# A graph layer on one core: the weights applied to h ahead of the product with adj, and more slots for the narrow column group

## What was changed

- After the LayerNorm, each block of eight tiles of h is turned (`turn`), and multiplied by W1 and W2 in one go (`weigh`). ScalarE copies h W2 to `g_sb`, VectorE adds the bias to h W1 and leaves the sum in `out_sb`. This goes on between the first group's loads. The LayerNorm runs in five parts in place of two.
- TensorE's weights for adj are then tiles of `g_sb`. After a group, VectorE scales the accumulator, and TensorE turns it back (`flip`) so that nodes lie on partitions; VectorE adds `out_sb`, takes the relu and adds x. The last block goes in two halves: `out_sb` is put into the bank ahead (`preload_self`) and the turned sums are accumulated on it.
- The four slots become one buffer; the last group uses it as nine slots of four narrow tiles, its loads bring four tiles (1808 KB) up to row block 5, then two, and one at the very end.
- The weights, bias, neighbor counts and the remainder rows of adj are loaded from ScalarE's queue. The last store is issued from SyncE as one DMA with the remainder rows in it.

The longer stretches that the change takes out stand in the kernel above and are left out of the diff.

```diff
+LAST_STEPS = (4, 4, 4, 4, 4, 4, 2, 2, 2, 1)
...
-            step = STEP if g < G - 1 else (2 if m < FULL else 1)
+            step = RUN if g < G - 1 else LAST_STEPS[m]
             LOADS += [(g, m, i, min(n, i + step)) for i in range(0, n, step)]
     FIRST_LOAD = [[ld[0] for ld in LOADS].index(g) for g in range(G)]
...
+    NARROW0 = FIRST_LOAD[G - 1]
+    def slot(n):
+        if n < NARROW0:
+            return n % WIDE_SLOTS, n % WIDE_SLOTS * RUN * WIDE, n // WIDE_SLOTS
+        k = n - NARROW0
+        return k % NARROW_SLOTS, k % NARROW_SLOTS * RUN * NARROW, k // NARROW_SLOTS
+    def loads_before(n):
+        if n < NARROW0:
+            return n - WIDE_SLOTS + 1
+        if n - NARROW0 >= NARROW_SLOTS:
+            return n - NARROW_SLOTS + 1
+        end = slot(n)[1] + RUN * NARROW - 1
+        return max(k for k in range(NARROW0) if k % WIDE_SLOTS <= end // (RUN * WIDE) and
+                   k % WIDE_SLOTS >= slot(n)[1] // (RUN * WIDE)) + 1
+    TURN_AFTER = {(0, 3): 1, (0, 7): 2, (0, 13): 3, (0, 21): 4}
+    WEIGH_AFTER = {(0, 5): 1, (0, 11): 2, (0, 19): 3, (0, 27): 4}
+    SPREAD_AFTER = {(0, 31 + b): b for b in range(BANKS)}
+    REM_AFTER = {(0, 37): 0, (1, 11): 1, (2, 3): 2}
+    FLIP_AFTER = {(1, 7): 0, (1, 9): 1, (2, 7): 2, (2, 11): 3}
+    PRELOAD_AFTER = (2, 23)
...
+        h_pairs = [sb(f"h_pairs{i}", [LANES, BT, F]) for i in range(2)]
+        ht = [sb(f"ht{i}", [LANES, BLOCK]) for i in range(2)]
+        ht_rows = sb("ht_rows", [LANES, BLOCK])
+        rnn_bc = sb("rnn_bc", [LANES, BANKS, RUN, LANES])
+        sums = [sb(f"sums{i}", [LANES, RUN, LANES]) for i in range(2)]
...
+        def half_runs(v, k):
+            return v[:, BT * LAST:TILES, :].rearrange("p (s k i) f -> p k s (i f)", s=2, k=2)[:, k, :, :]
+        def half_sides(k):
+            return y[k][:, 0:BLOCK // 2].rearrange("p (s j) -> p s j", s=2)
...
+            sp.dma_start(flat(x_sb[0:LAST_LANES, RUN * FULL:TILES, :]), runs(x[TAIL0:N, :], RUN)
+                         ).then_inc(x_loaded[1], 16)
+            for n in range(1, len(LOADS)):
                 load(n)
-                if n in (FIRST_LOAD[1] - 2, FIRST_LOAD[2] - 2):
-                    load_rem(LOADS[n][0] + 1)
             sp.wait_ge(out_ready, BANKS)
...
+            def load_small():
+                for s in range(2):
+                    for k in range(2):
+                        act.dma_start(w_both[s * F:(s + 1) * F, k * F:(k + 1) * F], fc_t[k * F:(k + 1) * F, :]
+                                      ).then_inc(weights_loaded, 16)
+                act.dma_start(bias[:], fc_b.rearrange("(a f) -> a f", a=1).to_broadcast([LANES, F])
+                              ).then_inc(bias_loaded, 16)
+                act.wait_ge(nn_cleared, 1)
+                act.dma_start(nn[0:2 * BANKS - 1, :], num_neighbors[0:TAIL0].rearrange("(m n) -> m n", n=BLOCK)
+                              ).then_inc(nn_loaded, 16)
+                act.dma_start(nn[2 * BANKS - 1:2 * BANKS, 0:LAST_W],
+                              num_neighbors[TAIL0:N].rearrange("(m n) -> m n", m=1)).then_inc(nn_loaded, 16)
+                load_rem(0)
...
+                if b < LAST:
+                    nc.scalar.activation(ht[b % 2][:], turned[:], ACT.Copy).then_inc(turned_copied, 1)
+                else:
+                    nc.scalar.activation(tile_major(ht_rows[HALF:LANES, :]),
+                                         turned[HALF:LANES, :].rearrange("k (i p) -> k i p", i=RUN), ACT.Copy)
+                    nc.scalar.activation(ht[b % 2][:], turned[:], ACT.Copy).then_inc(turned_copied, 1)
+            def copy_g(b):
+                act.wait_ge(weighed, b + 1)
+                for s in range(2):
+                    t0 = BT * b + RUN * s
+                    nc.scalar.activation(g_sb[:, t0:t0 + RUN, :],
+                                         y[s][:].rearrange("p (i k) -> p i k", i=RUN)[:, :, F:2 * F],
+                                         ACT.Copy).then_inc(g_copied, 1)
...
+            load_small()
+            for b in range(BANKS):
+                ln_square(b)
+                ln_std(b)
+                if b == 0:
+                    copy_turned(0)
                 else:
...
+                    copy_g(b - 1)
+                    copy_turned(b)
+            copy_g(LAST)
             for b in range(BANKS):
-                copy_turned(b)
                 copy_spread(b)
...
+            load_rem(1)
+            store(0)
+            load_rem(2)
+            store(1)
+            store(2)
...
+            def add_bias(b):
+                if b == 0:
+                    dve.wait_ge(bias_loaded, 16)
+                for s in range(2):
+                    t0 = BT * b + RUN * s
+                    dve.wait_ge(g_copied, 2 * b + s + 1)
+                    nc.vector.tensor_tensor(out_sb[:, t0:t0 + RUN, :],
+                                            y[s][:].rearrange("p (i k) -> p i k", i=RUN)[:, :, 0:F],
+                                            bias[:].unsqueeze(1).to_broadcast([LANES, RUN, F]),
+                                            ALU.add).then_inc(self_copied, 1)
...
-                nc.vector.tensor_tensor(sums[b % 2][:], acc[b][:], rnn_bc[:, b, :], ALU.mult).then_inc(scaled, 1)
+                    dve.wait_ge(flipped, b - 1)
+                nc.vector.tensor_tensor(sums[b % 2][:, i0:i1, :], tile_major(acc[b][:])[:, i0:i1, :],
+                                        rnn_bc[:, b, i0:i1, :], ALU.mult).then_inc(scaled, 1)
 
             def finish(b):
...
+                t0, t1 = BT * b, BT * (b + 1)
+                dve.wait_ge(flipped, b + 1)
+                nc.vector.tensor_tensor(out_sb[:, t0:t1, :], y[b % 2][:].rearrange("p (t f) -> p t f", f=F),
+                                        out_sb[:, t0:t1, :], ALU.add).then_inc(summed, 1)
+                dve.wait_ge(summed, b + 1)
+                nc.vector.scalar_tensor_tensor(out_sb[:, t0:t1, :], out_sb[:, t0:t1, :], 0.0, x_sb[:, t0:t1, :],
+                                               ALU.max, ALU.add).then_inc(out_ready, 1)
+            def finish_last():
+                for k in range(2):
+                    dve.wait_ge(flipped, LAST + k + 1)
+                    done = nc.vector.scalar_tensor_tensor(half_runs(out_sb, k), half_sides(k), 0.0,
+                                                          half_runs(x_sb, k), ALU.max, ALU.add)
+                done.then_inc(out_ready, 1)
...
+            def weigh(b):
+                pe.wait_ge(turned_copied, b + 1)
+                if b:
+                    pe.wait_ge(self_copied, 2 * b)
+                for i in range(RUN):
+                    for s in range(2):
+                        k = slice(s * F, (s + 1) * F)
+                        c = i * LANES
+                        apart = b == LAST and s == 1
+                        last = nc.tensor.matmul(y[s][:, c:c + (F if apart else 2 * F)], ht[b % 2][k, c:c + LANES],
+                                                w_both[k, 0:F if apart else 2 * F], start=True, stop=True)
+                        if apart:
+                            h = ht_rows[k, REM0 - TAIL0:LAST_W]
+                            if i < TAIL_RUN:
+                                h = ht_rows[k, i:REM0 - TAIL0:TAIL_RUN]
+                            rows = h.shape[1]
+                            last = nc.tensor.matmul(y[s][0:rows, c + F:c + 2 * F], h, w_both[k, F:2 * F],
+                                                    start=True, stop=True)
+                last.then_inc(weighed, 1)
...
+                        last = nc.tensor.matmul(acc[b][s * HALF:(s + 1) * HALF, 0:width], g_sb[:, t, :],
+                                                raw[:, c + c0:c + c0 + width], start=t == 0, stop=t == CH - 1,
+                                                tile_position=(0, s * HALF))
...
+            def flip(b):
+                pe.wait_ge(scaled, b + 1)
+                if b < 2:
+                    pe.wait_ge(spread_copied, BANKS)
+                else:
+                    pe.wait_ge(out_ready, b - 1)
                 for i in range(RUN):
...
+                    last = nc.tensor.transpose(y[b % 2][:].rearrange("p (s i f) -> p i s f", s=2, i=RUN)[:, i, :, :],
+                                               sums[b % 2][:, i, :], ident[:])
+                last.then_inc(flipped, 1)
+            def preload_self():
+                pe.wait_ge(out_ready, LAST)
+                for k in range(2):
+                    nc.tensor.matmul(half_sides(k), ident[:], half_runs(out_sb, k), start=True, stop=False)
+            def flip_last():
+                for k in range(2):
+                    pe.wait_ge(scaled, LAST + k + 1)
+                    for i in range(2):
+                        last = nc.tensor.matmul(half_sides(k)[:, :, i * F:(i + 1) * F],
+                                                sums[LAST % 2][:, 2 * k + i, :], ident[:], start=False, stop=i == 1)
+                    last.then_inc(flipped, 1)
```

(220 more changed lines are left out.)

158 lines of the change are left out of this document (50 added, 108 removed).

## What the kernel has to compute

```python
h = jnp.maximum(_layernorm(x, axis=-1), 0.0)      # x: 5000 x 64, float32
neighbors = adj @ h                               # adj: 5000 x 5000, float32, 100 MB
neighbors = neighbors / (num_neighbors[:, None] + 1e-7)
out = jnp.concatenate([h, neighbors], axis=-1) @ fc_w.T + fc_b   # fc_w: 64 x 128
return x + jax.nn.relu(out)
```

## The kernel as it stood

| | us |
|---|---|
| median of 3 runs | 265.1 |
| lowest, highest | 264.61, 266.35 |
| the profiled execution's own time | 265.31 |
| its span | 263.5 |
| TensorE (PE) busy | 220.4 |
| VectorE (DVE) busy | 27.2 |
| ScalarE (ACT) busy | 10.4 |

### One profiled run, no edit

How to read it: one execution, slowest core, us unless ns; L and a number is a source line. 1 busy time by engine, 2 the same in 40 slices (tenths; PEclk the granted TensorE clock), 3 DMA queues, 4 the chain that set the end, 5 groups by cost and what they waited for, 6 DMA issues and landing times.

```text
span 263.5 us, 2207 instructions
## 1 busy us (share of the span) xinstructions
PE 220.4 (84%) x1020; PEld 83.7 (32%) x1020; DVE 27.2 (10%) x42; ACT 10.4 (4%) x16; POOL 0.7 (0%) x6
## 2 busy tenths in 40 slices
PE   0086789689999899849999999965998999999783
PEld 0021223223333232213442344311222446555232
DVE  5236930000000000100010000100000101010002
ACT  3002000010110110000000000000000000000000
POOL 1000000000000000000000000000000000000000
PEclk9999599999999799979976999999599999999998
DMA  7999999999999999999999999999999698999961
GB/s 279 400 421 416 368 463 410 423 448 403 468 405 448 428 374 431 430 438 428 438 428 445 413 433 438 409 443 443 421 403 412 233 350 298 332 374 386 339 250 35
DMA packets 9022, 102.78 MB, mean 390 GB/s; under 512 B 1172, under 2 KB 3733, under 8 KB 6438
## 3 DMA queue, kind: packets, MB, share of 16 engines
q1 hardware_dynamic: 7670, 101.37, 93.5%
q10 hardware_dynamic: 1344, 1.28, 1.4%
HBM read 101.37 MB, written 1.28 MB: 390 GB/s over the span
## 4 chain that ended last, share of the span: by engine, by line
DMA 49%; PE 44%; SPq 5%; issue 0%; DVE 0%; DVEq 0%
DMA raw<-adj_group 49%; PE acc L354 35%; PE y L413 4%; PE y L394 2%; PE y L399 2%; SPq L180 2%; SPq L162 2%; PE acc L364 1%; SPq L189 0%; SPq L188 0%; SPq L171 0%; DVE sums L321 0%; SPq L177 0%; SPq L190 0%; SPq L174 0%
## 5 line engine op out<-in xcount | busy, mean ns | idle before, releaser
L354 PE MATMUL acc<-raw,h_sb 128*64 128x512 f32 (+1 forms) x780 | 187.8, 625 | 38.9 <-DMA raw<-adj_group 38.8
L354 PEld LDWEIGHTS acc<-raw,h_sb 128*64 128x64 f32 x780 | 61.6, 145 | 156.8 <-issue 112.2
L321 DVE TENSOR_TENSOR sums<-acc,rnn_bc 128x512 f32<-128x512 f32 x5 | 3.3, 687 | 141.6 <-PE acc L354 141.6
L327 DVE SCALAR_TENSOR_TENSOR out_sb<-y,x_sb 128x256 f32<-128x256 f32 x10 | 3.8, 420 | 77.1 <-PE y L413 77.1
L413 PEld LDWEIGHTS y<-w_nbr,sums 64*128 64x128 f32 x80 | 9.7, 316 | 4.9 <-issue 3.2
L413 PE MATMUL y<-w_nbr,sums 64*128 64x64 f32 x80 | 10.5, 398 | 0.8 <-DVE sums L321 0.8
L394 PE MATMUL y<-bias_run,ones 1*128 1x256 f32 x20 | 5.6, 400 | 0.0
L399 PE MATMUL y<-w_self,ht 64*128 64x64 f32 x80 | 5.5, 278 | 0.0
L225 ACT ACTIVATE ht<-turned 128x512 f32<-128x512 f32 x5 | 3.0, 597 | 63.7 <-PE turned L375 63.7
L399 PEld LDWEIGHTS y<-w_self,ht 64*128 64x128 f32 x80 | 4.9, 187 | 1.7 <-issue 1.7
L384 PE MATMUL y<-rnn,pick 10*64 10x512 f32 x20 | 5.4, 613 | 0.0
(11 more groups left out here) (23 smaller groups left out, 10.0 us busy)
## 6 DMA issues: line engine op xcount, KB each, us to landing
raw<-adj_group SPq DMA_DIRECT2D x18, 4096.0 KB, 30.5
raw<-adj_group SPq DMA_DIRECT2D x18, 904.0 KB, 7.2
raw<-adj_group SPq DMA_DIRECT2D x2, 3072.0 KB, 30.2
raw<-adj_group SPq DMA_DIRECT2D x3, 452.0 KB, 4.7
out<-out_sb ACTq DMA_DIRECT2D x2, 512.0 KB, 22.5
x_sb<-x SPq DMA_DIRECT2D x1, 896.0 KB
x_sb<-x SPq DMA_DIRECT2D x2, 128.0 KB, 2.1
adj_rem<-adj_group SPq DMA_DIRECT2D x2, 64.0 KB
```

The source lines that it names most:

```text
L321: nc.vector.tensor_tensor(sums[b % 2][:], acc[b][:], rnn_bc[:, b, :], ALU.mult).then_inc(scaled, 1)
L327: last = nc.vector.scalar_tensor_tensor(out_sb[:, t0:t0 + RUN, :], y[s][:, 0:RUN * F].rearrange("p (i f) -> p i f", f=F), 0.0, x_sb[:, t0: ...
L354: last = nc.tensor.matmul(acc[b][s * HALF:(s + 1) * HALF, 0:width], h_sb[:, h_of(t), :], raw[n % SLOTS][:, c + c0:c + c0 + width], start=t ...
```

## Forecast, written ahead of the run

The prediction took the DMA engines to bound most of the kernel, at 431 GB/s. From 265.1 us it took 13.1 for an earlier last load and 1.8 for a shorter tail: 250.2, stated as 250.5 us, range 247 to 256.

## On the chip

New time over old: 0.961, so faster.

The kernel after takes 254.95 us (median of 4 runs, 254.68 to 255.49) where the kernel before took 265.18 us over the runs beside it: ratio 0.961, 95% interval 0.958 to 0.965, that is 10.2 us less. The prediction was 250.5 us, range 247 to 256.

What follows compares the result with a forecast made beforehand.

Steps and rivals of the forecast that it cites:

- sum of 250.2: Whole kernel: 265.1 less 13.1 for the last load and 1.8 for the tail, stated as 250.5 us.
- the DMA engines set the pace: Most of the kernel: four wide loads take 38.9 us, 431 GB/s; that rate was carried on after 200 us.
- both parts mend the stage: From 200 us on: nine 1808 KB slots keep the queue full; W1, W2 and bias matmuls leave the stage.
- applying the weights to h ahead: First group only: costs TensorE time there, where a wide load leaves it some 2.6 us idle.
- the last load lands at 243 us: Last stage: about 18.5 MB at 431 GB/s take 43 us; landing at 243 in place of 256.16, 13.1 us less.
- TensorE adds 1.1 us behind the last landing: End of last stage: before, landing 256.16 and last product 257.26; the sum kept this gap without stating it.
- the tail shrinks to 1.5 us: Behind the last product: half scale, second half, two turned tiles, one finish; 1.5 in place of 3.3, 1.8 us less.
- the start would not move: Kernel start: first product waited for load 0, h W2 ready at about that time; nothing counted.
- The way to the other side: Wide loads: TensorE at its lower clock needs 14.2 us against 9.7 of transfer; about 268 us; slower by over 1%: 0.03.

## Afterwards

### Why the prediction was right on the gain, and by how much it was too large

The main cause. The forecast was 250.5 us (a sum of 250.2, rounded up), a gain of 14.6 us. The measured gain of 10.2 us (265.2 to 254.95, ratio 0.961, interval 0.958 to 0.965) comes from the last stage, the 904 narrow columns. There two limits stood close together in the kernel before, TensorE saturated and the queue of loads too short, and the change lifts both. With the nine slots put alone into the kernel before it took 261.96 us: the rate from 200 to 240 us rose to 418 to 426 GB/s, but TensorE then never waited from 200 us on, and its products ended 8 us after the transfers. With the whole change but the nine slots (four small slots kept) it took 260.18 us, since the rate fell to 341 GB/s from 200 to 220 us. With nine slots in the kernel before and most of the self and neighbor products of that stage left out (7.4 us of its time) it took 254.87 us, as much as with the whole change. So the full gain needs both, which bring 3.2 and 5.0 us one without the other (the 5.0 with the shorter tail in it). It needs nothing else of the change: what else the change does cancels, as in the profiled executions its last products end 2.0 us later than in that kernel (248.68 us and 246.72) and its tail is 1.2 us shorter.

Point by point:

- That the DMA engines set the pace and would carry on at their rate through the last stage. Right: from 200 to 240 us the rate went from 333 to 423 GB/s. With the products of that stage cut to 256 columns the kernel took 255.15 us, so in the kernel after the transfers are what bounds it.
- That both parts mend the stage. Right, but the prediction didn't ask what each would bring alone. The nine slots by themselves bring 3.2 us, and the change without them 5.0.
- That applying the weights to h ahead costs TensorE only time that it has to spare in the first group. Right: from 40 to 200 us both kernels moved 428 GB/s.
- That the last load lands at 243 us, from 18.5 MB moved after 200 us at 431 GB/s. This is the term that was mis-sized most. In the kernel with narrower products, where TensorE waits for the last load, it landed at 246.6 us, 3.6 us later, and the transfers of the kernel after end between 246 and 247 us too. Three parts of this can be read off. The start: by 200 us the kernel after had moved 0.6 MB less, 1.4 us of transfer. The rate: 423 and not 431 GB/s for 40 us, 0.3 MB or 0.7 us. And the end: the DMA engines don't finish together. In the kernel after the rate falls over three microseconds, as its last stretches show, together with the mean busy share of the 16 engines:

| window, us | 242 to 243 | 243 to 244 | 244 to 245 | 245 to 246 | 246 to 247 |
|---|---|---|---|---|---|
| GB/s | 412 | 398 | 333 | 199 | 65 |
| DMA share | 1.01 | 0.99 | 0.83 | 0.50 | 0.16 |

  These five stretches move 1.4 MB, which at 431 GB/s is 3.3 us, in about 4.7: 1.4 us. A sum of bytes over the mean rate has no place for this end, in which a growing part of the engines has nothing left to move. Why they don't end together was not tried.
- That TensorE adds 1.1 us behind the last landing, as in the kernel before (the sum takes this over without a word). It took about 2: the last five tiles were worked off in one piece of 4.54 us from 244.14 on, at 0.9 us each, while their transfers came closer together than that. With narrower products, where it was 1.1 us again, the time was no shorter beyond the uncertainty.
- That the tail shrinks to 1.5 us. It took 2.1 in place of 3.3: the two halves of the last block are finished on VectorE one behind the other, 0.42 us each, and the estimate counted one. (In the kernel before the tail has eight small matmuls, 16 records, and not 16 matmuls; the estimate doesn't hang on it.)
- That the start would not move, "h W2 is ready at about that time". The step failed, without the cost that one would fear from it. The first product began at 24.5 us in place of 14.4. The products h W2 of the first block waited for the weights until 14.68 us and were done at 16.76; then their copy stood behind the LayerNorm's square and square root of the next part on ScalarE, which wait for x:

```profile
14.68 2.08 PE L441 MATMUL y<-w_both,ht 64*128 64x128 f32 x16 [3.57 <-DMA w_both<-fc_t]
...
22.04 0.63 ACT L257 ACTIVATE out_sb<-cen 128x512 f32<-128x512 f32 x1 [10.29 <-DVE cen L334]
...
23.74 0.64 ACT L279 ACTIVATE g_sb<-y 128x256 f32<-128x256 f32 x2
24.52 8.89 PE L469 MATMUL acc<-raw,g_sb 128*64 128x512 f32 x32 [7.76 <-ACT g_sb L279]
```

  The four wide slots absorbed it: the rate from 20 to 40 us was 432 GB/s. The prediction had no such reason for counting nothing, so this term came out small by luck. What cost something was the rate before that, 316 GB/s to 20 us against 372. With the small loads put back on SyncE's queue behind adj load 1 it was 375, and the last products ended at 246.9 us in place of 248.7; the time of that kernel, 254.17 us, has an interval that overlaps that of after, so the price of the second queue is shown in the rate and only made likely in the time. The 1.8 us are likely too much for it, as the two profiled executions are the fastest and the slowest of their fours; by the bytes moved up to 40 us (15.0 to 15.2 MB in four kernels with the small loads on ScalarE's queue, 15.5 with them on SyncE's) it is 0.7 to 1.2 us. The Trainium skill, "DMA: Bandwidth & Descriptors", section "Queues, rings and completion order", says that each DMA engine takes turns between the queues that have work for it. The rows agree with that so far as the small loads' queue and the lower rate go together (316 to 332 GB/s to 20 us with them on the second queue, 375 without); that the turns are the mechanism was not tried.
- The way to the other side, a TensorE that loses its clock with more idle time. It did not happen: the granted clock was 0.98 in the mean from 40 to 200 us, against 0.94 before, though TensorE was busy for 137 us there and not 144. Where it did fall for a while, with narrower products, to 0.80 in the mean from 220 to 240 us, the rate was 420 GB/s all the same.

In the profiled execution, 255.49 us (the slowest of four; the median is 254.95), these come to the difference from the sum of 250.2 us: 3.6 for the last landing, 1.0 for the products behind it and 0.6 for the tail are 5.2 of 5.3 us.

### What to carry to other kernels

Where an engine is saturated and its supply is thin in the same stretch, undoing one limit shows the other at once: read what each part would leave standing before adding up gains. A busy share of 97% before and after can hide that the limit has changed sides; the chain of waits tells, by whether it still has a transfer in it. And add to bytes over the mean rate something for the end of the stream, where the rate falls off: here 1.4 us.

### What the runs showed of the hardware that was not expected

- Two products on the two column halves of TensorE run at the same time. Leaving out the one on the right in the narrow group changed nothing: eight tiles took 7.14 us with 16 records and with 32, and the kernel 254.81 us. Cutting the width to 256 columns did shorten them, to 1.95 us for four tiles (16 records) in place of 3.65. The Trainium skill, "TensorE: Matmul & The Clock Gate", section "Part 3: Packing small matmuls — row/col tiling", says that products at different places in the array run concurrently; this trace agrees. It means that a group with blocks of 512 and 392 columns pays for 512 columns, 0.9 us a tile, against 1.07 us of transfer (463 KB at 431 GB/s), where a wide tile had 1.78 against 2.43.
- A first product that starts 6 us later still (30.85 us in place of 24.52, with the small loads on SyncE's queue) left no mark on the end: the four wide slots hold 39 us of transfers (four times 9.7 us), and those went on meanwhile. The slots and the bytes give this as an estimate; how much later the start could be was not tried.
